# Batch boundary reordered, expert loads with fewer waits, last down-projection ahead of the next up-projection

### What is the reference?

```python
x = x + LN(attn_ref(LN(x)))                      # x: 4 x 1024 x 256, f32
x = x + LN(ffn_ref(LN(x)))

# attn_ref, E = 512, S = 128
uv = silu((LN(x) * ln_w + ln_b) @ uv_w.T + uv_b)  # u (512), v (512), base (128)
q, k = rope(base * gamma + beta)                 # two of each
kernel = square(relu(q @ k.T / sqrt(S) + bias))  # 1024 x 1024 per batch
out = (u * (kernel @ v)) @ o_w.T + o_b + x

# ffn_ref, 8 experts, 512 tokens each (fixed assignment), DFF = 1024
xa = LN(x) @ attn_w + attn_b + x
h = gelu(xa @ w1[e] + b1[e]);  y = h @ w2[e] + b2[e]
out = gelu(y @ next_w + next_b)
```

### What does the change do?

Transfers: the loads for the first expert no longer wait for the shortcuts (`x1_ready`), and the waits on v and k stand behind three of them; the waits taken away stand further on, before the work that overwrites those places. ScalarE and VectorE: in `stage1`, `kn_high` of step 0 goes ahead of the seventh v tile, the last u tile ahead of the last v tile, and the second `residual` ahead of the second `rope_q` and one `v_low`; in `stage2`, two `v_low` go from steps 1 and 2 to steps 3 and 4. Experts: both `down_last` come ahead of the next `up(e + 1, 0)`, and the second `y_evict` and `y_low` come from behind the next expert's first `hidden` and `h_low` to the end of their own expert.

```diff
@@ transfers
-            sp.wait_ge(x1_ready, TT * B)
             sp.wait_ge(uv_done, 18 * B)
-            sp.wait_ge(v_ready, TT * B)
-            sp.wait_ge(q_ready, 2 * B)
-            sp.wait_ge(k_ready, 2 * B)
             sp.dma_start(aw_raw[:, :, :], aw.rearrange("(k p) n -> p k n", p=P)).then_inc(aw_loaded, 16)
             load_x(0)
             sp.dma_start(w1_raw[:, :, :], w1_v[0]).then_inc(w1_loaded, 16)
+            sp.wait_ge(v_ready, TT * B)
+            sp.wait_ge(k_ready, 2 * B)
@@ ScalarE, stage1
                 for i in range(TT):
+                    if i == 6:
+                        kn_high(c, 0)
+                    if i == 7:
+                        u_tile(c, i)
                     v_tile(c, i)
                     if i == 0:
                         high(c, 0, q_staged, tq, q_hi, q_hi_ready)
-                    if i == 6:
-                        kn_high(c, 0)
-                    if i:
+                    if 0 < i < 7:
                         u_tile(c, i)
@@ ScalarE, stage2 of the last batch
                         if n == 12:
+                            act.wait_ge(v_ready, TT * B)
+                            act.wait_ge(q_ready, 2 * B)
+                            act.wait_ge(k_ready, 2 * B)
                             turned(0, 0)
@@ ScalarE, expert
                     if f == 0 and not first:
-                        y_evict(e - 1, 1)
                         w2_high(e, 1)
                         w1_high(e, 2)
...
                 y_evict(e, 0)
                 if not last:
                     w1_high(e + 1, 1)
+                    y_evict(e, 1)
@@ VectorE, stage1
                 low(c, 0, q_hi_ready, tq, q_hi, q_lo, q_ready)
+                residual(c - 1, 1, 1)
                 rope_q(c, 1)
                 v_low(c, 1)
-                residual(c - 1, 1, 1)
                 v_bias(c, 2)
@@ VectorE, stage2
-                    if n in (1, 2):
-                        if is_first(b):
-                            first_v_low(n + 5)
-                        else:
-                            v_low(b, n + 5)
+                    if n in (1, 2) and is_first(b):
+                        first_v_low(n + 5)
+                    if n in (3, 4) and not is_first(b):
+                        v_low(b, n + 3)
@@ VectorE, stage2 of the last batch
                         if n == 7:
+                            dve.wait_ge(x1_ready, TT * B)
                             inner(0)
@@ VectorE, expert
                     h_low(e, f)
-                    if f == 0 and not first:
-                        y_low(e - 1, 1)
...
                 y_low(e, 0)
                 if not last:
                     w1_low(e + 1, 1)
+                    y_low(e, 1)
@@ TensorE, expert
                 down_last(e, 0)
+                down_last(e, 1)
                 if not last:
                     up(e + 1, 0)
-                down_last(e, 1)
```

### What does the profiler show before the change?

One profiled execution on the slowest core, in us unless ns is written; L12 is line 12 of the kernel. 1 busy time (PEld: TensorE's weight loads), 2 busy tenths in 40 slices (PEclk: granted clock), 3 DMA queues, 4 the chain that ended last, 5 costly groups with the idle time before them and its releaser, 6 DMA issues.

```text
span 648.6 us, 9918 instructions
## 1 busy us (share of the span) xinstructions
PE 618.2 (95%) x3068; PEld 517.0 (80%) x3068; DVE 499.6 (77%) x921; ACT 405.8 (63%) x698; POOL 309.6 (48%) x341
## 2 busy tenths in 40 slices
PE   7988999999999999999999999999999999999994
PEld 6766788877888777888777888878887787878783
DVE  6789957789867789867889788676777777767755
ACT  4684436574627582727484436688787877888853
POOL 5577403865404865214864003845554453536333
PEclk9989999999999999999999999999999999999998
DMA  7203001003001012001014013333334333434202
GB/s 256 59 1 99 0 1 37 30 1 129 2 1 65 2 34 97 0 0 65 0 62 133 1 50 130 118 110 131 98 131 132 127 129 109 129 131 143 70 1 98
DMA packets 39872, 47.18 MB, mean 73 GB/s; under 512 B 2080, under 2 KB 36640, under 8 KB 39840
## 3 DMA queue, kind: packets, MB, share of 16 engines
q1 hardware_dynamic: 39136, 45.85, 21.7%
q10 hardware_dynamic: 704, 0.93, 0.5%
HBM read 38.00 MB, written 8.78 MB: 72 GB/s over the span
## 4 chain that ended last, share of the span: by engine, by line
PE 65%; DVE 14%; issue 8%; ACT 5%; POOL 5%; DMA 2%; SPq 0%; DVEq 0%; ACTq 0%; POOLq 0%
PE A L59 14%; PE A L61 14%; PE A L60 14%; PE W L59 7%; PE W L60 7%; PE W L61 7%; DVE kt L1239 3%; PE W L1783 2%; DVE xa_lo L1409 2%; ACT kn_hi L788 2%; DMA xin<-in_x 2%; DVE kn_lo L1225 2%; DVE h_lo L1414 1%; POOL tqs L534 1%; POOL xres L578 1%
## 5 line engine op out<-in xcount | busy, mean ns | idle before, releaser
L788 ACT ACTIVATE kn_hi<-kt 128x512 fp32r<-128x512 f32 x64 | 40.4, 632 | 113.4 <-DVE kt L1239 110.6
L59 PE MATMUL A<-kn_hi,v_lo 128*128 128x512 f32 x256 | 100.8, 394 | 4.6 <-DVE kn_lo L1225 4.4
L61 PE MATMUL A<-kn_hi,v_hi 128*128 128x512 f32 x256 | 99.7, 390 | 0.0
L60 PE MATMUL A<-kn_lo,v_hi 128*128 128x512 f32 x256 | 99.7, 389 | 0.0
L649 POOL TENSOR_TENSOR w_lo<-w_raw,w_hi 128x512 fp32r<-128x512 f32 x32 | 45.6, 1427 | 65.6 <-ACT w_hi L990 65.6
L1414 DVE TENSOR_TENSOR h_lo<-h,h_hi 128x512 fp32r<-128x512 f32 x64 | 52.9, 828 | 27.8 <-ACT h L963 27.8
L962 ACT ACTIVATE h_hi<-A,b1c 128x512 fp32r<-128x512 f32 x64 | 44.8, 700 | 35.9 <-PE A L61 27.6
L1234 DVE SCALAR_TENSOR_TENSOR kt<-W,bias 128x512 f32<-128x512 f32 x64 | 43.8, 685 | 28.0 <-PE W L61 28.0
L59 PEld LDWEIGHTS A<-kn_hi,v_lo 128*128 128x128 f32 x256 | 48.0, 188 | 19.0 <-DVE kn_lo L1225 6.3
L1225 DVE TENSOR_TENSOR kn_lo<-kt,kn_hi 128x512 fp32r<-128x512 f32 x64 | 49.5, 774 | 13.6 <-ACT kn_hi L788 10.9
L59 PE MATMUL A<-xa_hi,w_lo 128*128 128x512 f32 x128 | 52.0, 406 | 5.9 <-DVE xa_lo L1409 5.7
(11 more groups left out here) (229 smaller groups left out, 1786.5 us busy)
## 6 DMA issues: line engine op xcount, KB each, us to landing
w_raw<-in_w SPq DMA_DIRECT2D x16, 1024.0 KB, 5.3
xres<-in_x SPq DMA_DIRECT2D x8, 512.0 KB, 3.5
x_dram<-xres SPq DMA_DIRECT2D x8, 512.0 KB, 3.0
xf<-x_dram SPq DMA_DIRECT2D x16, 256.0 KB, 3.8
xr<-x_dram SPq DMA_DIRECT2D x16, 256.0 KB, 2.9
out<-xr SPq DMA_DIRECT2D x14, 256.0 KB, 2.3
xin<-in_x SPq DMA_DIRECT2D x3, 1024.0 KB, 5.6
xin<-in_x SPq DMA_DIRECT2D x2, 256.0 KB, 3.7
```

The source lines that it names most:

```text
L59: nc.tensor.matmul(out, w_lo, x_hi, start=start, stop=False)
L60: nc.tensor.matmul(out, w_hi, x_lo, start=False, stop=False)
L61: return nc.tensor.matmul(out, w_hi, x_hi, start=False, stop=stop)
L788: nc.scalar.activation(kn_hi[:, n % KR, :], kt[:, n % 2, :], ACT.Copy).then_inc(kn_hi_ready, 1)
```

### What were the times without the change?

| what | value |
|---|---|
| time, median of three | 649.9 us (649.37 to 650.59) |
| the profiled execution's own time | 650.63 us |
| its span | 648.6 us |
| granted TensorE clock, mean of the span | 0.993 |
| busy: PE, DVE, ACT, POOL | 618.2, 499.6, 405.8, 309.6 us |
| chain that ended last, by engine | PE 65%, DVE 14%, issue 8%, ACT 5%, POOL 5%, DMA 2% |
| matmuls of 512 columns in an unbroken run (timeline) | start 0.23 us apart |

### Faster or slower?

New time over old: 0.9865, so faster.

| what | value |
|---|---|
| time, median | 641.09 us (640.66 to 642.07); before 649.92 us |
| ratio to before | 0.9865, 95% interval 0.985 to 0.9881 |
| the profiled execution's own time, and its span | 640.66 us, 638.7 us |
| granted TensorE clock, mean of the span | 0.997 |
| busy: PE, DVE, ACT, POOL | 617.3, 498.0, 402.9, 310.6 us |

A forecast was written before the change was run, and what follows sets the result against it. TensorE, busy for 95% of the span, was taken to bound the kernel, so only its waits could be won: 4.9 + 3.9 + 2.0 = 10.8 us, giving 639.1, rounded to 639.5 us, range 636 to 644.

The forecast's parts named there:

- Experts: Seven changes of experts: six bank 1 matmuls cover TensorE's 0.9 us wait for xa_lo; 0.7 us won each, 4.9 in all.
- The stated reason for what came back: Third up-projection: hidden pair ends behind both y pairs and one weight piece, so TensorE may stand 0.1 to 0.4 us.
- The second residual: Three batch boundaries: made over 2 us earlier than needed, it ends TensorE's 1.3 us wait whole, 3.9 us in all.
- kn_lo: First steps at batch boundaries: kn_high sooner and two v_low moved out win about 0.7 us each, 2 us in all.
- The loads: First expert's loads: starting them earlier frees no TensorE wait that the forecast sees; nothing counted.
- The way to slower: Seven expert changes: hidden pair whole pair late, 0.45 us net lost each; VectorE eats boundary gains; about 653 us; slower 0.04.

### Why the prediction came out, and which terms were mis-sized

The kernel became 8.8 us faster (649.92 to 641.09); the forecast was 639.5, from a sum of 10.8 us won. The main cause is as forecast: TensorE, busy for 95% of the span before and 97% after, lost less time to waits at three batch boundaries (5.25 us less, by the distance between the same transposes in the two traces) and at seven changes of experts (3.7 us less). That the order of calls did it is shown by putting parts back: with the expert part alone put back the kernel took 644.70 us, and with only kn_high, the last u tile and the two v_low put back 644.73 us. Three of the four terms had the wrong size.

- **Experts, counted at 4.9 us: right in kind, 3.7 us.** The step was that six matmuls of the last down-projection cover TensorE's 0.9 us for xa_lo (the low part of the next expert's input, made by VectorE), and that 0.1 to 0.4 us come back at the third up-projection, for the hidden pair (ScalarE's two evictions of the first up-projection). All seven waits for xa_lo went, 5.7 us, and seven of 0.28 us on average came, 2.0 us. The sum took 0.7 us at each of seven changes: 0.9 us at all of them, which is 6.3 us, less 0.2 each. In the loop an expert became 0.62 us shorter (30.36 to 29.74), at the first two changes, where the waits for xa_lo were only 0.69 and 0.60 us, 0.4. The stated reason for what came back was wrong in part. It was put down to the hidden pair's place behind the second y pair in ScalarE's queue; with the y pair moved behind it, TensorE still waited 0.21 us and the kernel took 640.36 us, not told apart from the changed one. From the start of the first up-projection's last matmul to the hidden pair's end two evictions and two hand-overs pass, 2.0 us, and now only one up-projection (1.4 us) lies between, where an up-projection and six matmuls of the down-projection lay before.

- **The second residual, counted at 3.9 us: 1.6 us.** The step was that TensorE's wait of 1.3 us for the second residual's result goes at three boundaries once VectorE makes it ahead of rope_q, and that this is won whole. The wait did go at all three, but a wait that goes isn't time won. With the residual alone put back the wait returned whole, and the kernel took 642.12 us, 1.0 us more (1.6 by the distance between the transposes). TensorE, freed early, ran into the next things that weren't ready: a u tile of ScalarE (0.15 us shown, 0.42 lost) and VectorE's kn_lo, the low part of the squared scores (0.23 shown, 0.46 lost, and 0.18 at a later one). One reason was found: VectorE, now earlier, met GpSimd, and v_lo and q_lo took 1.18 and 1.78 us where each took 0.68 before, while an earlier v_lo went from 1.39 to 0.68. With q_lo moved behind the next v tile each boundary became 0.3 us shorter, and the kernel took 639.90 us; how much of it is the collision and how much the order on VectorE stays open. The next limit is ScalarE's chain from GpSimd's rates over anorm and k_hi to kn_high, with 1.06 us of standing for the rates in that kernel. That it would yield the rest wasn't tried.

- **kn_lo, counted at 2.0 us: 3.5 us.** The step took 0.7 us per boundary from the list of waits. But each wait costs about 0.27 us more than its shown length, since the list starts at a matmul's modelled end and the first matmul after it is slower. With the residual left in its old place and the rest changed, each boundary was 1.2 us shorter than before (94.79 to 93.59): the two waits of 0.7 us and twice 0.27. The two terms are separate: with these parts put back and the residual early, each boundary was 0.56 us shorter than before, the same as the residual wins beside them. Together they were forecast at 5.9 us and measured at 5.25, which is luck in part: one was far too large and the other too small.

- **The loads, counted at nothing: no wait freed, but not idle.** It was said that the earlier loads free no TensorE wait, and against the kernel before that agrees with the traces, which show none for a load. What was left out is that the two v_low moved two steps later, and that the first expert's loads used to wait for them. With the old waits alone put back the kernel took 647.54 us, 6.4 us more: the loads began at 341.6 us in place of 333.3, and ScalarE stood 2.67 and 5.39 us for the weights with kn_high behind them. In the kernel before, with the same waits of the loads and the v_low early, ScalarE stood 1.12 us at one of these weights, and TensorE shows no wait there. This points to the move of v_low as what needs the load part; the two together in their old form, with the rest changed, weren't tried.

- **The way to slower** (the hidden pair a whole pair late, VectorE eating the boundary, 653 us) didn't come: the hidden pair started 0.70 us after its up-projection's last matmul did, and 0.64 us with the y pair out of its way. The boundary did eat a part of the residual's gain, as feared, but not all.

### What carries over to other kernels?

What a wait of the bounding engine costs, its shown length and the restart behind it (here about 0.27 us), is an upper bound of what its removal brings; what stands behind it is taken off again: of 1.55 us at each boundary 0.55 were won. Look at what the engine meets next when it comes earlier, and put that out of the way in the same change. When a producer is moved later, search for everything that waits on its counter, transfers included; here the old waits of the loads would have cost 6.4 of the 8.8 us. To size many short waits, take the distance between two marks in the traces of both kernels rather than the sum of the list.

### What did the runs show of the hardware?

- A VectorE subtraction of two SBUF operands (128x512, f32) took 0.68 us with GpSimd idle or at pieces of 128x4 elements, and up to 1.18 and 1.78 us beside its elementwise work on 128x512; an addition that reads one operand from PSUM took 0.68 us in the same stretch. The Trainium skill, page "SBUF — State Buffer", section "Who interferes with whom", says that a VectorE instruction with two SBUF inputs contends with a GpSimd instruction that reads SBUF, and one with at most one SBUF input, outside the two-port modes, doesn't; for the 128x512 pieces the trace agrees. In this profile the contention shows as a longer instruction, not as idle time, and the longer one can be GpSimd's. Beside two such VectorE instructions of 0.68 us its k_lo took 2.22 us in the changed kernel, and 1.79 in the kernel before, where it overlapped one; the second k_lo of the boundary took 1.30 in both:

```profile
215.99 0.68 DVE L1200 TENSOR_TENSOR tq<-tq,cosT 128x512 f32<-128x512 f32 x1
216.59 0.68 DVE L1223 TENSOR_TENSOR v_lo<-stage,v_hi 128x512 fp32r<-128x512 f32 x1
```

```profile
216.21 2.22 POOL L557 TENSOR_TENSOR k_lo<-tk,k_hi 128x512 fp32r<-128x512 f32 x1 [2.21 <-ACT k_hi L815]
```

- Behind two TensorE waits of 1.25 and 2.82 us, whose ends lay 6.5 us apart, the granted clock was 0.60 over the next 4 us, that is mostly at 1.2 GHz, with 512-column matmuls 0.43 us apart in place of 0.23; in that execution this cost 1.7 us on top of the waits. Around one wait of 2.1 to 2.2 us that ends near 38 us of the span, in a part that is the same in all kernels, the clock fell in four of the eight profiled executions (0.89 from 32.4 to 48.6 us) and held at 1.00 in the other four.
